# Rows of a layernorm written by ScalarE, experts' tokens turned an expert ahead, and a last batch finished by VectorE, in a two-layer fp32 kernel

## The chip, the cores and the metric

The kernel is one program on one core of a Trainium2 chip. The metric is the device time of one execution in microseconds. Three runs of the kernel before took 608.24, 608.26 and 608.61 us; their median is 608.26 us. The execution that the profiler recorded took 609.36 us; from its first to its last instruction, which is the span on which all rows below are dated, it took 607.6 us.

## The reference

Two layers work on x of 16 batches x 256 tokens x 128 features (4096 rows). Everything is fp32 in and out. Each layer normalises the rows, runs an attention and a feed-forward on the normalised rows, and adds the product of the two.

```
xn = layernorm(x)
s = windowed attention(xn)             # 16 heads of 8, window of 32 keys, softmax, @ W_out
g = silu(mixture of experts(xn))       # top-1 of 8 experts, capacity 641, 128 -> 512 -> 128, gelu
x = x + s * g
xn = layernorm(x)
s = causal attention(xn)               # 16 heads of 8, sum + exp(denom_bias), @ Wo.T + bo
g = silu(coupling network(xn))         # 3 cycles of a 4-layer net on 4096 rows, and a small net on means
x = x + s * g

layernorm(x) = (x - mean) / sqrt(var + 1e-5)
```

## The kernel before

Each engine has its own list of instructions, written by hand, and runs it in order; semaphores tie the lists together. Batches are taken in pairs of buffers (`par` 0 and 1). Rows are also counted in 8 chunks of 512 rows (two batches), each of four tiles of 128 rows.

The program has these stages, in order:

- Layer 0: layernorm of all rows, routing of the tokens, and the windowed attention of batches 0 to 7 (`windowed(0, HALF)`), while GpSimd scatters the tokens into DRAM by expert.
- The eight experts. Per expert, TensorE turns six tiles of 112 tokens (transposes, line 933), VectorE copies them to SBUF (1552), TensorE does the eight matmuls of the first layer ("up", 944), ScalarE the gelus (1234), TensorE the 24 matmuls of the second ("down", 952), and VectorE adds the bias (1557). SyncE's queue loads the two weight tiles of 256 KB (456, 457) and the tokens of 336 KB (460) two experts ahead, and stores the results (451). The first expert's transposes stand behind a wait for the last attention output that ScalarE takes out of PSUM (1110).
- The windowed attention of batches 8 to 15 (`windowed(HALF, B)`). GpSimd at the same time gathers the experts' rows (526), weighs them (532), multiplies with the attention (539) and adds to x (544). In its step n ScalarE takes queries and keys (1082, 1085), does the exponentials of the two halves of batch n (`probs`, 1103 and 1105), spreads values (1096), and the tanh of a chunk (1062). VectorE takes maxima (1430), shifts (1437), turns the probabilities (1445), divides (1412 to 1423), and for a chunk does the gate (1338), the statistics (1315, 1319) and, for layer 1's layernorm, `normalise` (1326): XN = (X - mean) * inverse root. The inverse root is GpSimd's (505, 507). TensorE turns the normalised chunks (676) and ScalarE keeps them (`keep_new`, 1056).
- The coupling network of layer 1 (TensorE 988, 995, 1002, 1006, with ScalarE's gelus and tanhs, VectorE's updates). Its start still holds the statistics and normalise of chunks 5 to 7.
- Layer 1's causal attention (batches 0 to 15, three steps in flight), then the tail: for the last batch ScalarE copies the values' sums and the denominators out of PSUM (1186, 1187), VectorE inverts the denominators (1514 to 1522), GpSimd multiplies (`scale`, 612), TensorE projects (891), ScalarE copies the output (1193), and GpSimd adds the bias, gates and adds to x (`finish`: 617, 621, 627); SyncE stores (484).

The order of the work around the change is thus the order of the calls in each engine's list. The VectorE list of a late step of the second windowed attention has, behind `shift(n, par, 1)`:

```
if begin and c >= 0:
    if c >= 2:
        normalise(1, c - 2)
    gate(c)
    if c >= 1:
        statistics(1, c - 1)
```

## Time and profile before

| what | value |
|---|---|
| median of three runs | 608.26 us |
| profiled execution, its own time | 609.36 us |
| its span, first to last instruction | 607.6 us |
| TensorE matmuls busy | 504.8 us, 83% |
| VectorE busy | 447.2 us, 74% |
| ScalarE busy | 401.8 us, 66% |
| GpSimd busy | 248.3 us, 41% |
| experts | 109 to 209 us |
| second windowed attention | 210 to 303 us |
| coupling network | 303 to 385 us |
| causal attention and tail | 385 to 603 us |

The shares of busy time are averages over these stages, which have different limits. The chain of waits, followed back from the last instruction, gives each stretch to the engine that ended last there: by engine it holds TensorE for 47% of the span, VectorE for 25%, GpSimd for 8% and ScalarE for 7%. Rows of the timeline merge neighbouring instructions of one line; an idle time and what ended it stand in brackets.

### The profile page before, as it was taken

Reading aid. Unit: us, or ns where it says so; the run is one execution under the profiler, and the core shown is the slowest. Engines: PE = TensorE matmul, PEld = TensorE weight load, DVE = VectorE, ACT = ScalarE, POOL = GpSimd, SP = SyncE. Lnnn points to the kernel's source line nnn. Section 1 sums busy time; section 2 is a strip of 40 time slices with the busy share of each in tenths; the row PEclk is TensorE's granted clock in tenths of the full one; section 3 lists DMA queues with packets and bytes.
Section 4 is the critical chain, followed back from the end, with each engine's and each line's share of the span. In section 5 each row is a group of like instructions: output and inputs, shape, how many; then the busy total and the mean of one; then the engine's idle time right before and its main releaser. Section 6 shows DMA issues by size and latency. Waiting matters only on the chain.

```text
span 607.6 us, 19724 instructions
## 1 busy us (share of the span) xinstructions
PE 504.8 (83%) x8006; PEld 350.6 (58%) x8006; DVE 447.2 (74%) x857; ACT 401.8 (66%) x1157; POOL 248.3 (41%) x258
## 2 busy tenths in 40 slices
PE   3979976889898878676699997798999989999872
PEld 2957765677677667565532223455666656666551
DVE  6699996121112159899898888989999999999970
ACT  1269992323422489676487779688888888887850
POOL 5327720000000068886440000545566666667533
PEclk9999996799999979877699999799999999999987
DMA  9511130024322111110055520000000000000000
GB/s 275 156 50 56 54 103 2 1 81 126 114 81 81 47 46 38 29 33 6 2 120 123 109 64 1 2 3 2 12 11 18 9 9 9 9 11 15 11 11 26
DMA packets 27422, 29.68 MB, mean 49 GB/s; under 512 B 4833, under 2 KB 19170, under 8 KB 27362
## 3 DMA queue, kind: packets, MB, share of 16 engines
q1 hardware_dynamic: 25314, 24.64, 15.3%
q0 software_dynamic: 2048, 4.20, 2.4%
q8 instruction: 43, 0.70, 0.5%
q14 instruction: 17, 0.14, 0.1%
HBM read 12.84 MB, written 9.70 MB: 37 GB/s over the span
## 4 chain that ended last, share of the span: by engine, by line
PE 47%; DVE 25%; issue 10%; POOL 8%; ACT 7%; DMA 1%; DVEq 0%; POOLq 0%; ACTq 0%
PE ps L879 12%; PE ps L952 7%; PE ps L856 7%; DVE MX L1494 5%; DVE BIG L1505 5%; PE ps L944 4%; POOL BIG L526 4%; PE ps L988 3%; ACT BIG L1234 3%; DVE BIG L1445 3%; PE ps L684 2%; DVE MX L1430 2%; DVE XN L1326 2%; PE ps L1006 2%; PE ps L764 2%
## 5 line engine op out<-in xcount | busy, mean ns | idle before, releaser
L1172 ACT ACTIVATE PRS<-ps,MX 128x32 f32<-128x32 f32 (+5 forms) x384 | 103.6, 431 | 17.0 <-DVE MX L1494 16.9
L1494 DVE TENSOR_REDUCE MX<-ps 128x4 f32<-128x512 f32 (+7 forms) x128 | 92.1, 739 | 15.3 <-PE ps L862 15.3
L856 PE MATMUL ps<-kz,qy 64*128 64x384 f32 (+7 forms) x512 | 86.0, 449 | 5.0 <-POOL qy L594 2.7
L526 POOL DMA_INDIRECT BIG<-y_rows,SLOT x32 | 31.0, 968 | 141.7 <-DMA y_rows<-GATES 132.9
L1234 ACT ACTIVATE BIG<-ps,b 128x336 f32<-128x336 f32 x64 | 33.2, 541 | 56.0 <-PE ps L944 54.3
L1557 DVE TENSOR_TENSOR GATES<-ps,b 112x384 f32<-112x384 f32 x16 | 8.9, 558 | 82.9 <-PE ps L952 82.9
L879 PE MATMUL ps<-BIG,Vbd 128*32 128x256 f32 (+7 forms) x1024 | 55.7, 295 | 16.8 <-DVE BIG L1505 16.8
L1505 DVE STREAM_TRANSPOSE BIG<-PRS 128x512 f32<-128x512 f32 (+2 forms) x96 | 61.3, 665 | 0.0
L1172 ACT ACTIVATE XNS<-ps,MX 128x256 f32<-128x256 f32 (+1 forms) x128 | 47.6, 518 | 15.7 <-DVE MX L1494 15.7
L856 PEld LDWEIGHTS ps<-kz,qy 64*128 64x128 f32 x512 | 41.6, 190 | 22.4 <-issue 14.8
L879 PE MATMUL ps<-BIG,cf 128*32 128x256 f32 (+7 forms) x1024 | 52.4, 290 | 0.0
L952 PE MATMUL ps<-BIG 128*112 128x128 f32 x384 | 43.9, 274 | 6.1 <-ACT BIG L1234 6.1
L592 POOL TENSOR_TENSOR kz<-qkT,cf 128x512 f32<-128x512 f32 x16 | 16.7, 1042 | 78.6 <-ACT qkT L1161 78.6
L879 PEld LDWEIGHTS ps<-BIG,Vbd 128*32 128x32 f32 x1024 | 27.0, 110 | 37.5 <-issue 17.3
L952 PEld LDWEIGHTS ps<-BIG 128*112 128x112 f32 x384 | 42.3, 177 | 10.3 <-issue 5.3
L1430 DVE TENSOR_REDUCE MX<-ps 128x16 f32<-128x1024 f32 x32 | 38.1, 1192 | 7.4 <-PE ps L752 7.4
L944 PE MATMUL ps<-BIG 128*128 128x336 f32 x128 | 39.6, 464 | 4.0 <-DVE BIG L1552 2.3
L517 POOL DMA_INDIRECT xin_rows<-XN,SLOT x32 | 31.4, 980 | 25.5 <-DVE SLOT L1401 16.0
L603 POOL TENSOR_TENSOR Vbd<-GATES,cf 128x1024 f32<-128x1024 f32 x16 | 34.6, 2160 | 11.5 <-ACT GATES L1180 11.5
L752 PEld LDWEIGHTS ps<-kz,qy 64*128 64x128 f32 x512 | 36.9, 205 | 2.9 <-ACT qy L1085 1.9
L1445 DVE STREAM_TRANSPOSE BIG<-PRS 128x896 f32<-128x896 f32 (+1 forms) x32 | 36.7, 1148 | 2.2 <-ACT PRS L1105 1.8
L752 PE MATMUL ps<-kz,qy 64*128 64x128 f32 (+1 forms) x512 | 37.0, 289 | 1.4 <-ACT qy L1085 1.4
(160 smaller groups left out, 1133.7 us busy)
## 6 DMA issues: line engine op xcount, KB each, us to landing
BIG<-BIG SPq DMA_DIRECT2D x48, 128.0 KB, 2.3
BIG<-in_L_ffn_W_dram SPq DMA_DIRECT2D x16, 256.0 KB, 3.5
xin_rows<-zeros SPq DMA_DIRECT2D x1, 2688.0 KB
BIG<-xin_rows SPq DMA_DIRECT2D x8, 336.0 KB, 4.8
y_rows<-GATES SPq DMA_DIRECT2D x8, 336.0 KB, 2.9
X<-in_L_attn_x_dram SPq DMA_DIRECT2D x4, 512.0 KB, 6.3
out_dram<-OB SPq DMA_DIRECT2D x16, 128.0 KB, 1.8
b<-in_L_ffn_b_dram SPq DMA_DIRECT2D x1, 512.0 KB, 4.9
```

Source lines behind the costliest of these rows:

```text
L526: pool.indirect_dma_start(G[:, t, :], None, y_rows, bass.IndirectOffsetOnAxis(SLOT[:, t:t + 1], 0)).then_inc(gathered[c], 16)
L752: last = pe.matmul(both, q, kz[r:r + 64, par, :, k0:k0 + kn], start=False, stop=True, skip_group_check=True, tile_position=(r, 0))
L856: pe.matmul(both, q, kz[r:r + 64, par, :, 0:kn], start=(at == 0), stop=False, skip_group_check=True, tile_position=(r, 0))
L879: last = pe.matmul(psO[32 * g:32 * g + 32, part * S + q0:part * S + S], w, PT1[:, par, g, kb, q0:S], start=first and part == 0, stop=True, ...
L944: pe.matmul(PS[1 + (k % 4) // 2][:, k % 2, 0:C2], W1s[:, par, P * f:P * f + P], EBT[:, par, C2 * h:C2 * h + C2], start=True, stop=True).th ...
L952: t = pe.matmul(PS[3][0:ER, h, D * i:D * i + D], HT[:, f, at:at + ER], W2s[:, par, f, :], start=(f == 0), stop=(f == FC - 1))
L1172: last = act.activation(PR1[slot][:, to:to + kn], PS[slot][:, i, src:src + kn], ACT.Exp, bias=MX1[:, slot, j, i, g:g + 1])
L1234: act.activation(HT[:, f, C2 * h:C2 * h + C2], PS[1 + (k % 4) // 2][:, k % 2, 0:C2], ACT.Gelu, bias=b1[:, ds(FC * e + f, 1)]).then_inc(moe ...
L1430: dve.tensor_reduce(MX[:, u, :], PS[u][:, :, :].rearrange("p g (j k) -> p (g j) k", k=64), AX.X, ALU.max, negate=True).then_inc(A.largest_ ...
L1445: dve.transpose(PT0[:, par, :, 224 * u:224 * u + 224 + 32 * u], PR[:, u, :, 32 - 32 * u:S]).then_inc(A.turned, 1)
L1494: a = dve.tensor_reduce(MX1[:, slot, j, :, :], PS[slot][:, :, at:at + 2 * kn].rearrange("p i (g k) -> p i g k", g=2), AX.X, ALU.max, negat ...
L1505: a = dve.transpose(PT1[:, par, :, 0:j + 1, 32 * j:32 * j + 32], PR1[slot][:, 2 * at:2 * at + 4 * kn].rearrange("p (g k q) -> p g k q", g= ...
```

## The change

There are three parts, in different stages.

1. Experts. The transposes of expert e + 1 are issued behind the "up" matmuls of expert e (`turn_tokens`), and VectorE's copies of them ahead of the bias additions of expert e (`keep_tokens`). The first expert's transposes stand ahead of the last projection of the first windowed attention. From the second expert on, SyncE's queue issues the load of the tokens ahead of the two loads of weights.
2. Layer 1's `normalise` of chunks 0 to 5 is done by ScalarE as Identity(RS * X + NM), four activations of 128x128 a chunk, with NM = -mean * RS. GpSimd makes NM with two more small operations in each `inverse_root` of layer 1, and signals `scale` behind them. Chunks 6 and 7 stay with VectorE.
3. Tail. For batch 15 ScalarE copies only the denominators; VectorE multiplies straight from PSUM, and after the projection adds the bias from PSUM, gates and adds to x; ScalarE's last output copy and GpSimd's last `scale` and `finish` go. In the last step one group of batch 14's value matmuls stands behind the last scores.

```diff
@@ -453,12 +455,15 @@
...
             def expert(e, par, age, left):
                 after(sp, moe["down"], 2 * e - 2)
-                sp.dma_start(W1s[:, par, :], w1_dram[:, ds(e * FF, FF)]).then_inc(experts_in[par], 16)
-                sp.dma_start(W2s[:, par, :, :], w2_dram[:, ds(e * FC, FC), :]).then_inc(experts_in[par], 16)
                 if age == 0:
+                    sp.dma_start(W1s[:, par, :], w1_dram[:, ds(e * FF, FF)]).then_inc(experts_in[par], 16)
+                    sp.dma_start(W2s[:, par, :, :], w2_dram[:, ds(e * FC, FC), :]).then_inc(experts_in[par], 16)
                     sp.wait_ge(scattered, 16 * TILES)
                 sp.dma_start(EB[:, par, :, :], xin_view[:, ds(e, 1), :, :].rearrange("r a i d -> r (a i) d")
                              ).then_inc(rows_in[par], 16)
+                if age:
+                    sp.dma_start(W1s[:, par, :], w1_dram[:, ds(e * FF, FF)]).then_inc(experts_in[par], 16)
+                    sp.dma_start(W2s[:, par, :, :], w2_dram[:, ds(e * FC, FC), :]).then_inc(experts_in[par], 16)
                 if age:
                     store(e - 1, 1 - par)
...
             def keep(n, par, age, left):
-                sp.wait_ge(L1.fin_ready, n + 1)
+                if left:
+                    sp.wait_ge(L1.fin_ready, n + 1)
+                else:
+                    sp.wait_ge(L1.last_steps, 3)
                 sp.dma_start(out_dram[:, ds(2 * n, 2), :], OB[:, par, :, :]).then_inc(stored[par], 16)
...
                 pool.wait_ge(m["stats"], c + 1)
                 pool.tensor_scalar(VE[:, c, :], MV[:, c, :, 1], EPS, None, ALU.add).then_inc(m["shifted"], 1)
                 pool.wait_ge(m["shifted"], c + 1)
-                pool.tensor_tensor(RS[:, c, :], VE[:, c, :], powc[:, :], ALU.pow).then_inc(m["scale"], 1)
+                if i == 0:
+                    pool.tensor_tensor(RS[:, c, :], VE[:, c, :], powc[:, :], ALU.pow).then_inc(m["scale"], 1)
+                else:
+                    pool.tensor_tensor(RS[:, c, :], VE[:, c, :], powc[:, :], ALU.pow).then_inc(m["root"], 1)
+                    pool.tensor_scalar(NM[:, c, :], MV[:, c, :, 0], -1.0, None, ALU.mult).then_inc(m["minus"], 1)
+                    pool.wait_ge(m["root"], c + 1)
+                    pool.wait_ge(m["minus"], c + 1)
+                    pool.tensor_tensor(NM[:, c, :], NM[:, c, :], RS[:, c, :], ALU.mult).then_inc(m["scale"], 1)
...
                 if not left:
                     scale(n - 1, 1 - par)
                     finish(n - 2, par)
-                    scale(n, par)
                     finish(n - 1, 1 - par)
-                    finish(n, par)
...
+                    if not left and not begin:
+                        turn_tokens(0, 0)
                     if not left:
                         project(A, w_out0, n, par)
...
-                        if u in A.KEYS_AT and age:
+                        if u in A.KEYS_AT and age and (left or u < 4):
                             values(n - 1, 1 - par, u)
                         if u == 4 and left:
                             v(n + 1, 1 - par)
                     if not left:
+                        values(n - 1, 1 - par, 4)
                         project(n - 2, par)
...
+            def turn_tokens(e, par):
+
+                pe.wait_ge(rows_in[par], arrived(e, par))
                 after(pe, moe["cols"], 2 * e)
                 for i in range(ET):
                     t = pe.transpose(PS[0][:, i // 3, ER * (i % 3):ER * (i % 3) + ER], EB[:, par, i, :],
                                      const["ident"][0:ER, 0:ER])
                     if i % 3 == 2:
                         t.then_inc(moe["turned"], 1)
-                pe.wait_ge(experts_in[par], 2 * arrived)
+
+            windowed(0, HALF)
+
+            def expert(e, par, age, left):
+
+                pe.wait_ge(experts_in[par], 2 * arrived(e, par))
                 for f in range(FC):
                     for h in (0, 1):
...
+                if left:
+                    turn_tokens(e + 1, 1 - par)
                 for h in (0, 1):
                     pe.wait_ge(moe["gelu"], 8 * e + 8)
...
+            def normalise(c):
+                m = norm[1]
+                act.wait_ge(m["scale"], c + 1)
+                for t in range(CT):
+                    a = act.activation(XN[:, CT * c + t, :], X[:, CT * c + t, :], ACT.Identity,
+                                       bias=NM[:, c, t:t + 1], scale=RS[:, c, t:t + 1])
+                a.then_inc(m["rows"], 1)
...
                         keep(n - 2, par)
                     if left:
                         spread(n + 1, 1 - par)
+                    if begin and n >= HALF + 4:
+                        normalise(n - HALF - 4)
                     probs(n, par, 1)
                     if begin and n >= HALF + 1:
                         tanh_of(n - HALF - 1)
@@ -1139,8 +1173,10 @@
                         keep(n - 1, 1 - par)
...
                         tanh_of(7)
+                        normalise(4)
                         keep_new(2)
                         keep_new(3)
+                        normalise(5)
                         keep_new(4)
                     if not left:
                         keep(n, par)
...
                     act.wait_ge(A.pv_made, n + 1)
                     after(act, A.o_ready, n - 1)
                     act.activation(OS[:, par, 0:S], psO[:, 0:S], ACT.Copy)
+                    act.activation(OS[:, par, S:2 * S], psO[:, S:2 * S], ACT.Identity, bias=ebias[:, 0:1]).then_inc(A.sums_kept, 1)
+
+                def keep_last_sums(n, par):
+
+                    act.wait_ge(A.pv_made, n + 1)
                     act.activation(OS[:, par, S:2 * S], psO[:, S:2 * S], ACT.Identity, bias=ebias[:, 0:1]).then_inc(A.sums_kept, 1)
                 def keep_out(n, par):
@@ -1208,9 +1249,8 @@
                             keep_sums(n - 1, 1 - par)
                     if not left:
                         keep_out(n - 2, par)
-                        keep_sums(n, par)
+                        keep_last_sums(n, par)
                         keep_out(n - 1, 1 - par)
-                        keep_out(n, par)
...
@@ -1457,8 +1497,6 @@
                     shift(n, par, 1)
                     c = n - HALF - 2
                     if begin and c >= 0:
-                        if c >= 2:
-                            normalise(1, c - 2)
                         gate(c)
                         if c >= 1:
                             statistics(1, c - 1)
@@ -1474,7 +1512,6 @@
                     if not left and begin:
                         statistics(1, 5)
                         gate(6)
-                        normalise(1, 4)
                     if not left:
                         for part in range(4):
                             divide(A, n, par, part)
...
+                def finish_last(n, par):
+
+                    dve.wait_ge(A.inverses_made, n + 1)
+                    dve.wait_ge(A.o_ready, n)
+                    dve.tensor_tensor(oT[:, par, :], psO[:, 0:S], RD[:, par, :], ALU.mult).then_inc(A.o_ready, 1)
+
+                    c = Chain(dve, A.last_steps)
+                    rows = SG[:, par, 0:2, :]
+                    dve.wait_ge(A.fin_ready, n - 1)
+                    dve.wait_ge(A.out_made, n + 1)
+                    c.link(dve.tensor_tensor(rows, psX[:, 0:S].rearrange("p (t d) -> p t d", d=D),
+                                             bo[:, :].unsqueeze(1).broadcast_to([P, 2, D]), ALU.add))
+                    c.link(dve.tensor_tensor(rows, rows, XN[:, 2 * n:2 * n + 2, :], ALU.mult))
+                    dve.wait_ge(stored[par], 16 * (n // 2))
+                    dve.tensor_tensor(OB[:, par, :, :], X[:, 2 * n:2 * n + 2, :], rows, ALU.add).then_inc(A.last_steps, 1)
...
                             invert(n, par, part)
+                        finish_last(n, par)
...
-            def expert(e, par, age, left):
+            def keep_tokens(e, par):
                 for h in (0, 1):
                     dve.wait_ge(moe["turned"], 2 * e + h + 1)
                     after(dve, moe["up"], 8 * e - 8)
                     dve.tensor_copy(EBT[:, par, C2 * h:C2 * h + C2], PS[0][:, h, 0:C2]).then_inc(moe["cols"], 1)
+
+            def expert(e, par, age, left):
+                if age == 0 and par == 0:
+                    keep_tokens(e, par)
+                if left:
+                    keep_tokens(e + 1, 1 - par)
                 after(dve, y_stored[par], 16 * (e // 2) if isinstance(e, int) else even(e, par))
                 for h in (0, 1):
@@ -1611,8 +1672,6 @@
                         c = first_chunk + h
                         dve.scalar_tensor_tensor(XN[:, CT * c:CT * c + CT, :].rearrange("p t d -> p (t d)"), UT[:, c, :], 1.0,
                                                  U[:, c, :], ALU.add, ALU.mult).then_inc(f["gate"], 1)
-                if (step, p, k, s) == ("load", 0, 0, 1):
-                    normalise(1, 5)
```

TensorE's list at the handover from the first windowed attention to the experts, before (`w_out,oT` is the projection of batch 7, `cf,BIG` the transposes of an expert, 128x336 its up and 112x128 its down matmuls):

```order
L772 MATMUL ps<-BIG,cf 32x32 x4
L717 MATMUL ps<-w_out,oT 128x128 x2
L933 MATMUL ps<-cf,BIG 128x112 x6
L944 MATMUL ps<-BIG 128x336 x8
L952 MATMUL ps<-BIG 112x128 x24
L933 MATMUL ps<-cf,BIG 128x112 x6
L944 MATMUL ps<-BIG 128x336 x8
L952 MATMUL ps<-BIG 112x128 x24
```

The same place now:

```order
L785 MATMUL ps<-BIG,cf 32x32 x4
L950 MATMUL ps<-cf,BIG 128x112 x6
L730 MATMUL ps<-w_out,oT 128x128 x2
L966 MATMUL ps<-BIG 128x336 x8
L950 MATMUL ps<-cf,BIG 128x112 x6
L976 MATMUL ps<-BIG 112x128 x24
L966 MATMUL ps<-BIG 128x336 x8
L950 MATMUL ps<-cf,BIG 128x112 x6
```

The transposes have moved ahead of the last projection, and from between down and up to between up and down.

ScalarE's list in step 13 of the windowed attention, before (`kz`, `qy` take keys and queries, `Vbd` spreads the values of batch 14, the 128x64 row is batch 13's second half, `XN<-BIG` the tanh of a chunk):

```order
L1110 ACTIVATE BIG<-ps 128x256
L1096 ACTIVATE Vbd<-ps 32x32x8 x4
L1103 ACTIVATE PRS<-ps,MX 128x64 x4
L1105 ACTIVATE PRS<-PRS 128x4x192
L1062 ACTIVATE XN<-BIG 128x512
```

And now:

```order
L1142 ACTIVATE BIG<-ps 128x256
L1128 ACTIVATE Vbd<-ps 32x32x8 x4
L1088 ACTIVATE XN<-X,NM,RS 128x128 x4
L1135 ACTIVATE PRS<-ps,MX 128x64 x4
L1137 ACTIVATE PRS<-PRS 128x4x192
L1094 ACTIVATE XN<-BIG 128x512
```

The four new activations stand between the spreading of values and the exponentials of the second half.

## Rows read from the trace of the kernel before

**Rows 1.** Timeline of one expert (start us, us, engine line op out<-in):
```profile
129.96 5.49 PE L952 MATMUL ps<-BIG 128*112 128x128 f32 x48 [0.72 <-ACT BIG L1234]
135.29 0.74 PE L933 MATMUL ps<-cf,BIG 112*128 112x112 f32 x6
...
136.22 0.37 SPq L451 DMA_DIRECT2D y_rows<-GATES  x1
...
136.60 4.78 PE L944 MATMUL ps<-BIG 128*128 128x336 f32 x16 [0.56 <-DVE BIG L1552]
136.87 0.36 SPq L456 DMA_DIRECT2D BIG<-in_L_ffn_W_dram  x1
...
137.96 0.35 SPq L460 DMA_DIRECT2D BIG<-xin_rows  x1
142.18 5.49 PE L952 MATMUL ps<-BIG 128*112 128x128 f32 x48 [0.80 <-ACT BIG L1234]
```

**Rows 2.** Lines 456 (first weights) and 460 (tokens) by themselves, eight transfers each:
```profile
DMA to landing us min/median/max: 2.9/3.4/3.5
...
DMA to landing us min/median/max: 3.3/4.8/5.7
```

**Rows 3.** Timeline at the handover to the first expert:
```profile
109.03 0.39 ACT L1110 ACTIVATE BIG<-ps 128x256 f32<-128x256 f32 x1 [6.10 <-PE ps L717]
...
110.98 6.19 PE L944 MATMUL ps<-BIG 128*128 128x336 f32 x16
```

**Rows 4.** Timeline of steps 13 and 15 of the second windowed attention:
```profile
271.63 0.93 ACT L1103 ACTIVATE PRS<-ps,MX 128x64 f32<-128x64 f32 x4
...
272.43 0.86 ACT L1105 ACTIVATE PRS<-PRS 128x768 f32<-128x768 f32 x1
...
274.01 1.20 DVE L1445 STREAM_TRANSPOSE BIG<-PRS 128x1024 f32<-128x1024 f32 x1
...
275.14 0.39 DVE L1423 TENSOR_TENSOR oT<-ps,RD 128x256 f32<-128x256 f32 x1
...
290.04 0.86 ACT L1105 ACTIVATE PRS<-PRS 128x768 f32<-128x768 f32 x1
...
294.96 1.20 DVE L1445 STREAM_TRANSPOSE BIG<-PRS 128x1024 f32<-128x1024 f32 x1
```

**Rows 5.** Line 1326 alone from 257 to 292 us (us, busy and count, granted clock, DMA):
```profile
257.00:292.00 35.00, 5.88 (x16) 0.75 0.07 17
```

**Rows 6.** Groups by shape (busy us, mean ns of one; idle before):
```profile
L1172 ACT ACTIVATE PRS<-ps,MX 128x128 f32<-128x128 f32 x64 | 18.9, 415 | 0.2 <-DVE MX L1494 0.2
L1082 ACT ACTIVATE kz<-ps,cf 128x256 f32<-128x256 f32 x32 | 13.6, 486 | 12.1 <-PE ps L709 12.1
...
L507 POOL TENSOR_TENSOR RS<-VE,powc 128x4 f32<-128x4 f32 x16 | 17.0, 1063 | 1.3
...
L505 POOL TENSOR_SCALAR VE<-MV 128x4 f32<-128x4 f32 x16 | 4.1, 254 | 16.2 <-DVE MV L1319 16.2
```

**Rows 7.** Timeline from the attention into the coupling network:
```profile
304.14 0.42 ACT L1110 ACTIVATE BIG<-ps 128x256 f32<-128x256 f32 x1
...
308.50 1.92 DVE L1326 TENSOR_SCALAR XN<-X,MV,RS 128x128 f32<-128x128 f32 x4
...
311.26 0.25 ACT L1255 ACTIVATE GA<-ps,sc 128x12 f32<-128x12 f32 x1
```

**Rows 8.** Timeline of the tail:
```profile
594.14 0.38 ACT L1186 ACTIVATE XTS<-ps 128x256 f32<-128x256 f32 x1 [6.29 <-PE ps L879]
...
595.79 0.45 DVE L1522 STREAM_TRANSPOSE RD<-RC 128x256 f32<-128x256 f32 x1
...
597.09 0.71 PE L891 MATMUL ps<-w_out,oT 128*128 128x128 f32 x4 [2.38 <-POOL oT L612]
...
597.90 0.72 POOL L621 TENSOR_TENSOR GATES<-GATES,XN 128x256 f32<-128x256 f32 x1 [0.18 <-POOL GATES L617]
...
602.03 0.38 SPq L484 DMA_DIRECT2D out_dram<-OB  x1
```

More of the change, by code:

```diff
@@ L291, in two_blocks @@
         RS = sb("RS", [P, CHUNKS, CT])
+        NM = sb("NM", [P, CHUNKS, CT])
         GATES = sb("GATES", [P, 4 * CT * D])
@@ L370, in two_blocks @@
                 for i, own in enumerate((("half", "logits", "logits_kept"),
-                                         ("weighted", "product", "tanh", "gated", "added", "rows")))]
+                                         ("weighted", "product", "tanh", "gated", "added", "rows", "root", "minus")))]
         route = {s: sem(f"r_{s}") for s in ("vec", "shifted", "exp", "onehot", "counts", "tail", "slots")}
@@ L923, in causal, with arrived @@
                     each_late(pe, step)
-            windowed(0, HALF)
-            def expert(e, par, age, left):
-                arrived = 16 * (e // 2 + 1) if isinstance(e, int) else even(e, par) + 16
-                pe.wait_ge(rows_in[par], arrived)
+            def arrived(e, par):
+                return 16 * (e // 2 + 1) if isinstance(e, int) else even(e, par) + 16
+            def turn_tokens(e, par):
+                pe.wait_ge(rows_in[par], arrived(e, par))
                 after(pe, moe["cols"], 2 * e)
@@ L1488, in causal @@
                 A = L1
+                psO, psX = PS[3][:, 0, :], PS[3][:, 1, :]
                 def largest(n, par, u):
@@ L1545, in _ @@
             windowed(0, HALF)
-            def expert(e, par, age, left):
+            def keep_tokens(e, par):
                 for h in (0, 1):
```

1 line of the change is left out of this document (added).

## The prediction

> **What bounds the kernel now.** I read the page's busy shares and its chain of waits first: no engine is full, and the chain changes hands from stage to stage, so each of the three parts is priced in its own stage. They are far apart and their gains add up; between them the coupling network and the causal attention only shift.
>
> *Experts.* The timeline of one expert [rows 1] shows a ring. The down matmuls end at 129.96 + 5.49 = 135.45 us. Behind them TensorE turns the next tokens (135.29, 0.74 us), VectorE copies, and the first up matmul starts at 136.60: 1.15 us in which TensorE does no product. The ups run 4.78 us to 141.38, at ScalarE's pace, and TensorE then waits 0.80 us for the last gelu before the downs at 142.18. The next six gaps between down and up read 1.1 to 1.2 us too. So the transposes lie on the path where they are, and a hole of 0.80 us lies 5 us away.
>
> *Second windowed attention, late steps.* Here VectorE is the engine that is never idle, and its line 1326 stands in the chain of waits of steps 12 to 15. What the reader is to see in the timeline [rows 4] is how close ScalarE follows: in step 13 its exponentials end at 272.43 + 0.86 = 273.29 and VectorE's turn of them starts at 274.01, 0.7 us later. In step 15 the distance is 294.96 - 290.90 = 4.1 us; in steps 12 and 14 the same two rows stand 2.5 and 3.2 us apart.
>
> *Tail.* One thing after another [rows 8]: copy, three small VectorE steps, GpSimd, projection, copy, and then GpSimd's two `finish` of three 0.72 us steps each, in line, until the last store is issued at 602.03.
>
> **Part 1, experts.** Seven gaps of 1.15 us go: 8.05 us. The six transposes take 0.74 us and are put into the 0.80 us hole [rows 1]; I charge 0.3 us in all for spilling over. VectorE's copies (two) then lie beside the downs, where VectorE is idle, and its bias additions behind them are not later, since the transposes precede the downs. At the handover the first transposes went behind ScalarE's copy, which ends at 109.42, and the ups began at 110.98 [rows 3]. Now they and their copies are done beside VectorE's last division and the projection, and the ups follow the copy at once: 1.5 us less. The first expert's tokens landed long before.
>
> What is late next are the tokens. Down ends at T = 135.45; SyncE issues the store at 136.22, the first load at 136.87 (T + 1.4) and, third, the tokens at 137.96 [rows 1]. They are for the expert after the next. Before, they had until T + 12 us; now they are wanted where the ups end, T + 4.8. The change therefore issues them first, at T + 1.4. A transfer in that place, the 256 KB of line 456, landed in 3.5 us here and in 2.9 to 3.5 over all eight; the tokens, third in line, in 3.3 to 5.7 [rows 2]. In this expert line 456 landed at 140.4 and the tokens at 143.7, 592 KB later, so the 80 KB more that the tokens have cost about 0.4 us: I take 3.9 us. Bounds: 3.3 and 5.7. The stall is landing - 3.4, here 0.5 us, and hits experts 2 to 7, six times: 2.9 us. The weights behind have 11 us more. Sum of part 1: -8.05 - 1.5 + 0.3 + 2.9 = -6.3 us.
>
> **Part 2, normalise on ScalarE.** VectorE loses 16 operations of line 1326 in steps 12 to 15, 5.88 us [rows 5], four groups of 1.1, 1.1, 1.6 and 2.1 us, and 1.2 us of waiting for GpSimd's root ahead of the first. ScalarE gains four activations a chunk. None with two pointer operands stands in the trace. One alone with a bias pointer and 128 columns took 0.415, and a scale pointer makes 0.486 out of the 0.42 of a plain copy of 256 columns [rows 6, 7], so 0.49 for one alone and 1.95 for four as upper bound; four in a run of 64 columns took 0.93 [rows 4], the lower one. With their overlap I take 1.6 us. No table load is added, as Identity runs between exponentials already. GpSimd gets two operations on 128x4: between 0.25 (line 505) and 1.06 (line 507, a power) each [rows 6]; I take 0.25, near the plain arithmetic, some 0.6 us a chunk with waits. The root was ready at least 1 us before ScalarE comes to it, so this costs nothing in the steps.
>
> The new operations stand ahead of `probs(n, 1)`, behind which the probabilities' turn on VectorE waits, and ScalarE does not idle there. So in each step the turn comes earlier by the smaller of two numbers: VectorE's gain so far plus what it lost, or the gain so far plus the distance above less 1.6. Step 12: min(2.3, 2.5 - 1.6) = 0.9. Step 13: min(0.9 + 1.1, 0.9 + 0.7 - 1.6) = 0. Step 14: min(1.6, 3.2 - 1.6) = 1.6. Step 15: min(1.6 + 2.1, 1.6 + 4.1 - 1.6) = 3.7. ScalarE has hardly a pause left in this, so I count 3.3 us at the last turn. Of 7.1 us that VectorE sheds less than half arrives.
>
> Then chunk 5. Its normalise leaves VectorE (1.1 us) where VectorE waits anyway, for the root at 308.50 [rows 7]. On ScalarE it stands ahead of `keep_new(4)` and of the last attention copy (304.14), behind which GpSimd's product, ScalarE's first gelus and the mean network's tanh (311.26, on which VectorE's coupling waits) are all in line, without a pause worth 1.6 us. Chunk 4's is hidden in a wait of 3 us. So 1.6 us is given back: part 2 brings -3.3 + 1.6 = -1.7 us.
>
> By the Trainium skill (ScalarE: Activation LUTs, What ACT_TABLE_LOAD costs) an ACTIVATE with a bias pointer takes 280 ns + 0.833 ns per column, a further pointer adds 93 ns and neighbours overlap by 93 ns. An estimate from this page is 1.64 us a chunk; the sum by it would be the same within 0.1 us a chunk.
>
> **Part 3, tail.** New order from 594.14 [rows 8]: without the first copy everything is 0.28 us earlier, and the inverses end at 595.79 + 0.45 - 0.28 = 595.96. VectorE's product takes 0.39 (the same operation, oT, in rows 4), the projection 0.71: 597.1. Three VectorE operations of the same size, 0.39 each and 0.07 for each wait, end at 598.5, and the store follows, where it was issued at 602.03. `finish` of batch 14 on GpSimd starts at 595.2 now and ends at 597.8 (three steps of 0.72 with 0.18 between), so its store is out first. -3.5 us; bounds -2.9 (VectorE's operations at GpSimd's 0.72 each would add 1.3, which I halve) and -3.8. The value matmuls moved behind the last scores change nothing: VectorE is busy with earlier turns when those scores come.
>
> **Sum.** -6.3 - 1.7 - 3.5 = -11.5 us. Against the profiled execution's own 609.36 that is 597.9; the median of the runs lies 1.1 us below it, so I forecast 596.8 us.
>
> **Rivals.**
> A. *Tokens in time and VectorE's gain kept.* The tokens land in 3.3 us, as their fastest did [rows 2], no stall: part 1 is -9.2. The four activations take nearer 1.0 us: every step gains 0.6 more or the full VectorE time, part 2 is -4.0. Together -16.7: 591.6 us. For it: the other transfer in that place took at most 3.5. Against: the tokens are larger and the store goes ahead of them.
> B. *ScalarE becomes the bound.* Four activations at 1.95 and waits for `scale`, with GpSimd's operations at 1.06 each, put 2.7 us more on step 14 and 15 together and 1.5 on the rest; part 2 becomes +2.5: 601.0 us. For it: the 0.7 us of step 13. Against: the wide distances of the others.
> The Trainium skill (ScalarE: Activation LUTs, Rules for kernel authors) advises VectorE, not ScalarE, for additions and products, which is what this part undoes. Here the trace has 1.1 us a chunk on VectorE for some 1.6 on ScalarE, so the rule would bear rival B.
> C. *Tokens at their old median.* Landing 4.8: stall 1.4 x 6 = 8.4, part 1 only -0.8: 602.2 us.
> D. *Slower: tokens always late.* The same mechanism, placed at every expert from the second on. All else is worth -9.25 - 1.7 - 3.5 = -14.4, so from a stall of 2.4 us, a landing of 5.8 us, the kernel is slower than before. At 6.4 us it is 18 - 14.4 = +3.6: 611.9 us. For it: 5.7 us was seen, with 512 KB ahead. Against: these now stand behind.
> That the transposes stay where they were is excluded by the new order of the list.
>
> **How the numbers follow.** Forecast (593.5 to 599.5) 0.50, A 0.20, B 0.18, C 0.08, D 0.04. The range reaches from A to C: 591.0 to 602.5. A measurement of this kernel tells about 0.2% (1.2 us) from no change. Faster 0.95: all but D and a sliver between C and D; same 0.01; slower 0.04.
>
> **What would show it.** Experts: the first up matmul within 0.1 us of the last down, transposes between ups and downs, a period of 11.1 us plus a stall, and the wait ahead of line 950 named as the load of xin_rows; the first ups 1.5 us behind the last windowed projection less than before. Attention: `XN<-X,NM,RS` x4 near 1.6 us, VectorE's turns now waiting for ScalarE in steps 12 and 13, steps of 9.8 us instead of 10.2 to 10.7, and ScalarE's first gelu later against the last projection. Tail: the 7.9 us from 594.14 to the last store's issue become 4.4. I am wrong if the token load lands later than 4.5 us after its issue, if an activation takes over 0.5 us in the run, or if TensorE's granted clock in the late steps, 0.75 in rows 5, moves by more than 0.1.

## The result, and the profile after

The kernel after takes 599.11 us (median of four runs, 598.67 to 601.67) against 608.25 us before. The ratio is 0.9861, with a 95% interval of 0.9832 to 0.9889: 8.5 us less, between 6.8 and 10.2 (the medians lie 9.1 us apart). The forecast was 596.8 us, in a range of 591.0 to 602.5: the time is inside, and three quarters of the forecast gain are there. The profiled execution took 601.67 us (span 599.8), 7.7 us less than that of before. That the time is so near is in part luck. The stalls for the tokens cost 7.1 us instead of 2.9, and moving `normalise` gave nothing instead of 1.7; the rest of part 1 gave 3.3 us more than forecast.

The page's chain of waits after, shares by engine. TensorE holds 50%, VectorE 20% where it held 25%, ScalarE 10% where it held 7%, and DMA, 1% before, now has 5%:

```profile
PE 50%; DVE 20%; ACT 10%; issue 9%; DMA 5%; POOL 4%; SPq 0%; DVEq 0%; ACTq 0%; POOLq 0%
```

Waits of the kernel after (who waited, for whom: us, times, longest). These answer the DMA's and ScalarE's shares:

```profile
PE ps L950 <- DMA BIG<-xin_rows: 8.4, 6, 1.8
...
DVE BIG L1485 <- ACT PRS L1137: 6.9, 6, 1.9
```

Line 950 is the transposes of the tokens (933 before), line 462 their load (460), line 1485 VectorE's turn of the probabilities (1445), line 1088 the new activations. TensorE waits six times for the tokens, 8.4 us in all. Line 462 alone says why:

```profile
DMA to landing us min/median/max: 3.1/4.5/4.9
```

The timeline after, at the handover and through the first two experts (start us, us, engine line op out<-in):

```profile
108.46 0.38 ACT L1142 ACTIVATE BIG<-ps 128x256 f32<-128x256 f32 x1 [5.59 <-PE ps L730]
108.89 2.53 PE L966 MATMUL ps<-BIG 128*128 128x336 f32 x8 [0.56 <-ACT BIG L1142]
...
111.72 2.53 PE L966 MATMUL ps<-BIG 128*128 128x336 f32 x8 [0.30 <-ACT BIG L1274]
...
114.96 5.50 PE L976 MATMUL ps<-BIG 128*112 128x128 f32 x48
...
120.30 4.69 PE L966 MATMUL ps<-BIG 128*128 128x336 f32 x16
...
121.81 0.36 SPq L462 DMA_DIRECT2D BIG<-xin_rows  x1
...
126.38 0.79 PE L950 MATMUL ps<-cf,BIG 112*128 112x112 f32 x6 [1.40 <-DMA BIG<-xin_rows]
...
127.01 5.41 PE L976 MATMUL ps<-BIG 128*112 128x128 f32 x48
...
132.25 2.14 PE L966 MATMUL ps<-BIG 128*128 128x336 f32 x7
```

Against [rows 1] the gap between down and up is gone: ups start at 120.30 and 132.25 where the last down ends. In its place stands a new hole between ups and downs. The tokens are issued at 121.81 and landed 4.5 us later; the ups had ended at 124.99. Against [rows 3] the first ups come 0.43 us behind the start of the copy instead of 1.95, 1.5 us less as forecast, and all sixteen then end at 114.25, 5.4 us after they began, instead of after 6.2. What ends 0.5 us sooner ahead of that is the projection itself: the same four matmuls (lines 717 and 730) take 0.71 us instead of 1.22, now that TensorE has the transposes to do ahead of them where it waited 1.90 us before.

The tail after, same view, where [rows 8] had 7.9 us from the first copy to the last store's issue. The stores' row is three issues merged; the last ends at 589.42 + 6.19 = 595.61 and begins some 0.4 us earlier:

```profile
590.70 0.47 ACT L1228 ACTIVATE XTS<-ps,ebias 128x256 f32<-128x256 f32 x1 [6.30 <-PE ps L894]
...
592.55 0.42 DVE L1567 TENSOR_TENSOR oT<-ps,RD 128x256 f32<-128x256 f32 x1
...
593.03 0.71 PE L906 MATMUL ps<-w_out,oT 128*128 128x128 f32 x4 [1.77 <-DVE oT L1567]
...
594.77 0.43 DVE L1577 TENSOR_TENSOR OB<-X,GATES 128x256 f32<-128x256 f32 x1
```

```profile
589.42 6.19 SPq L492 DMA_DIRECT2D out_dram<-OB  x3
```

That is 4.5 us from 590.70 to 595.2: 3.4 us less.

### The profile page after: what moved, and what is told of

It reads as the page before. It is cut to its first block, busy times and chain, and to the rows that moved or that the text cites. A ratio compares the mean times of both kernels' runs of the same rounds, so it can differ in the third digit from the quotient of the medians.

```text
span 599.8 us, 19748 instructions
## 1 busy us (share of the span) xinstructions
PE 502.5 (84%) x8006; PEld 348.9 (58%) x8006; DVE 445.2 (74%) x837; ACT 409.3 (68%) x1179; POOL 249.5 (42%) x270
## 4 chain that ended last, share of the span: by engine, by line
PE 50%; DVE 20%; ACT 10%; issue 9%; DMA 5%; POOL 4%; SPq 0%; DVEq 0%; ACTq 0%; POOLq 0%
PE ps L894 12%; PE ps L976 7%; PE ps L871 7%; DVE MX L1532 5%; DVE BIG L1543 5%; DMA BIG<-xin_rows 5%; PE ps L1012 4%; DVE BIG L1485 2%; PE ps L777 2%; PE ps L1030 2%; PE ps L697 2%; PE ps L1026 2%; PE ps L785 2%; PE ps L1019 2%; ACT Vbd L1128 2%
## 5 line engine op out<-in xcount | busy, mean ns | idle before, releaser
L966 PE MATMUL ps<-BIG 128*128 128x336 f32 x128 | 37.9, 448 | 0.9 <-ACT BIG L1142 0.6
L1607 DVE COPY BIG<-ps 128x336 f32<-128x336 f32 x16 | 7.4, 502 | 41.8 <-PE ps L950 41.8
```

The lines of the kernel that those rows point to most:

```text
L966: pe.matmul(PS[1 + (k % 4) // 2][:, k % 2, 0:C2], W1s[:, par, P * f:P * f + P], EBT[:, par, C2 * h:C2 * h + C2], start=True, stop=True).th ...
```

## The experiments

Times are medians. The runs of before beside them had medians of 607.6 to 608.8 us. To set stages apart, I also read from each trace the start of VectorE's last bias addition of the experts (call it Y; 208.54 before, 203.00 after) and count the later stages from there: to the last `oT` product of the second windowed attention ("last product"), and to the coupling's first AB operation ("AB").

**Each part alone.** Three kernels, each the kernel before with one of the three parts of the change (the helpers of the others stand unused).

> The kernel before with the experts' part of the change alone (tokens turned an expert ahead, token loads first). Theory, from the trace of the changed kernel: -5.6 us, because every expert from the second on still waits 0.8 to 1.7 us for its tokens. Rival, my forecast's terms: -6.3 us. If part 1 carried more than that (over 7.5 us), another part of the change would have to cost time.

Measured: 604.37 us, ratio 0.9921 (0.9893 to 0.9949): -4.8 us, between -6.5 and -3.1, which holds the theory's -5.6 and the forecast's -6.3. The trace shows the same six waits for the tokens, 8.1 us. Behind the first and longest of them, 1.88 us, the downs ran at a lower clock and took 7.05 us instead of 5.41, so this one execution (605.68 us, 1.3 above the median) gains less in the experts than the kernel after.

> The kernel before with the rows of chunks 0 to 5 normalised by ScalarE and nothing else. Theory: +0 to +2 us. The activations stand ahead of the second half's exponentials, TensorE waits longer for them, and the matmuls behind each such pause run at the lower clock. Rival, my forecast's term: -1.7 us.

Measured: 608.59 us, ratio 1.0001 (0.9985 to 1.0017): nothing, within 1 us. In its trace the last product comes 91.60 us behind Y, but already the sixth product from the end was 0.7 us earlier than before, ahead of any changed step. Without that the steps gain 1.7 us, and at AB (102.15) 0.1 us is left. That is more at the last product than the kernel after will show below with its activations in the same place; why is answered in the part on the prediction.

> The kernel before with the last batch finished by VectorE and nothing else. Both the forecast and the trace of the changed kernel have -3.3 to -3.5 us. If it is under -2.5 or over -4.5 the tail is tied to what comes before it.

Measured: 604.69 us, ratio 0.9940 (0.9917 to 0.9964): -3.65 us, between -5.0 and -2.2.

The first and third ratios multiply to 0.9861, which is the ratio of the whole. So within these intervals the change is parts 1 and 3; part 2 is worth nothing as it stands. The reverse case, the kernel after with `normalise` given back to VectorE:

```diff
+                        if c >= 2:
+                            normalise(1, c - 2)
                         gate(c)
...
-                    if begin and n >= HALF + 4:
-                        normalise(n - HALF - 4)
                     probs(n, par, 1)
```

> The changed kernel with all of layer 1's normalise back on VectorE (parts 1 and 3 stay). Theory: faster than the changed kernel by 0 to 2 us, 597 to 599 us. Rival, my forecast: slower than it by 1.7 us, about 600.8 us. If the three parts add up, this run is the sum of the runs with part 1 and part 3 alone.

Measured: 600.70 us, ratio 0.9867 (0.9836 to 0.9898), against 0.9861 with it: the same, within about 3 us. The median is the rival's, the ratios lie only 0.4 us apart, and intervals this wide exclude neither the theory nor the rival. It is part 2 alone, above, that excludes a gain of 1.7 us.

**The tokens' place in the queue.** First the kernel after with SyncE's old order, weights ahead of tokens:

```diff
             def expert(e, par, age, left):
                 after(sp, moe["down"], 2 * e - 2)
+                sp.dma_start(W1s[:, par, :], ...)
+                sp.dma_start(W2s[:, par, :, :], ...)
                 ...
                 sp.dma_start(EB[:, par, :, :], xin_view[...])
-                if age:
-                    sp.dma_start(W1s ...), sp.dma_start(W2s ...)
```

> The changed kernel with the two weight loads again ahead of the token load, as before. Theory (the token load's landing is what the experts wait for): it is issued 1.1 us later and lands third, 4.6 to 5.7 us after its issue as before, so each of six experts waits about 1.5 to 2.2 us longer, +9 to +13 us against the changed kernel. Rival (the wait is not the transfer but the time its semaphore needs): within 1 us per expert, under +6 us.

Measured: 620.68 us, ratio 1.0201 (1.0164 to 1.0238): 21 us more than after, and 12 us more than before. More than any expectation. Its timeline in the second expert:

```profile
119.01 4.69 PE L963 MATMUL ps<-BIG 128*128 128x336 f32 x16
127.43 1.38 PE L947 MATMUL ps<-cf,BIG 112*128 112x112 f32 x6 [3.73 <-DMA BIG<-xin_rows]
128.60 7.49 PE L973 MATMUL ps<-BIG 128*112 128x128 f32 x48
```

Behind the pause of 3.73 us the same six transposes take 1.38 us instead of 0.79, and the same 48 downs 7.49 instead of 5.41. The window view gives the granted clock of the experts (us of the window, TensorE busy and count, granted clock, DMA share, GB/s), here and then for the kernel after, where TensorE also waits six times, for 0.9 to 1.8 us:

```profile
117.00:222.00 105.00, 85.29 (x501) 0.89 0.25 73
```

```profile
117.00:203.00 86.00, 76.82 (x516) 1.00 0.30 89
```

So a late load costs its lateness, and here 2.1 us of downs at a lower clock behind it. The six waits are 2.6 to 3.7 us long, 19.0 in all. Five of the six groups of downs behind them take 6.43 to 7.62 us, and the last, behind a wait of 2.58, takes 5.41 as usual. From ups to downs the six take 20.6 us more than 5.41 each, where the kernel after has 7.9 more, and the downs lose 8.1: together 20.8 us, and from the first bias addition to Y the trace is 20.9 us longer (105.97 against 85.12). This is the mechanism of the prediction's rival D, built.

Then the other direction. The tokens of expert e + 1 go to the buffer that is free once expert e - 1's are turned, so they can be loaded together with the weights of expert e, a whole expert earlier:

```diff
+            def tokens(e, par):
+                sp.dma_start(EB[:, par, :, :], xin_view[...]).then_inc(rows_in[par], 16)
             def expert(e, par, age, left):
                 after(sp, moe["down"], 2 * e - 2)
                 (both loads of weights, first)
+                if left:
+                    after(sp, moe["turned"], 2 * e)
+                    tokens(e + 1, 1 - par)
```

> The changed kernel with the tokens of expert e + 1 loaded when the weights of expert e are, an expert earlier (their buffer is free by then), behind the weights. Theory: the six waits of 1.30, 1.29, 1.72, 1.55, 1.15 and 0.84 us (ups to downs, against 5.41 us in the last expert) go, -7.9 us against the changed kernel, down matmuls 5.4 to 5.6 us behind the ups. Rival: the transposes do not fit into the pause before the downs and 0.5 us per expert stays, -4.5 us.

Measured: 594.40 us, ratio 0.9766 (0.9741 to 0.9792): 5.8 us less than the kernel after by the ratios, between the 7.9 of the theory and the 4.5 of the rival. Its timeline:

```profile
121.36 4.69 PE L969 MATMUL ps<-BIG 128*128 128x336 f32 x16
125.89 0.74 PE L953 MATMUL ps<-cf,BIG 112*128 112x112 f32 x6
126.77 5.49 PE L979 MATMUL ps<-BIG 128*112 128x128 f32 x48
132.10 4.69 PE L969 MATMUL ps<-BIG 128*128 128x336 f32 x16
```

No wait for a load is left; ups to downs is 5.41 us where the kernel after had 6.71, and the period is 10.74 us in this expert and at most 10.81 in the others. From the first bias addition to Y, seven periods and the 2.5 us between an expert's two additions, before took 87.74 us (120.80 to 208.54), after 85.12, this kernel 78.06. So the stalls of the kernel after cost 7.1 us in its own trace. The transposes fit, against the rival; in four experts TensorE still waits 0.22 us for ScalarE's gelus ahead of the downs.

**Where ScalarE's normalise stands.** The kernel after with the four activations behind the second exponential and the tanh instead of ahead of them:

```diff
-                    if begin and n >= HALF + 4:
-                        normalise(n - HALF - 4)
                     probs(n, par, 1)
                     if begin and n >= HALF + 1:
                         tanh_of(n - HALF - 1)
+                    if begin and n >= HALF + 4:
+                        normalise(n - HALF - 4)
```

> The changed kernel with ScalarE's four activations of a chunk moved behind the second half's exponentials and the tanh, instead of ahead of them. Theory (what cancels VectorE's gain is the exponentials' delay, and the lower clock behind it): 1 to 4 us faster than the changed kernel. Rival (ScalarE has too little time in a step, wherever they stand): no difference, since they then delay the keys and queries of the next step.

Measured: 599.48 us, ratio 0.9850 (0.9824 to 0.9877): by its time no difference from the kernel after. But the trace of the attention is different. VectorE's turn of the second half in steps 12 and 15:

```profile
256.57 1.25 DVE L1485 STREAM_TRANSPOSE BIG<-PRS 128x1024 f32<-128x1024 f32 x1 [0.22 <-ACT PRS L1137]
...
286.91 1.20 DVE L1485 STREAM_TRANSPOSE BIG<-PRS 128x1024 f32<-128x1024 f32 x1
```

Hardly a wait for ScalarE is left. Counted from Y, the four turns start at

| step | before | after | normalise late |
|---|---|---|---|
| 12 | 55.24 | 54.96 | 53.30 |
| 13 | 65.47 | 65.39 | 64.11 |
| 14 | 76.16 | 77.02 | 74.27 |
| 15 | 86.42 | 86.43 | 83.64 |
| last product | 93.99 | 93.49 | 91.20 |
| AB | 103.01 | 104.07 | 103.41 |

Of the 2.3 us by which the last product is earlier than in the kernel after, 0.7 are left at AB. TensorE's first matmuls of the network ran slower in this execution (the third group of line 1012 took 2.08 us); in the kernel below with the same late placement and the tokens ahead that group took 1.12 us, and from the last product to AB it needed 10.58 us, where this one needed 12.21.

The next kernel takes most of ScalarE's new work away instead and leaves it where the change put it. Only the last of the four activations of a chunk is done, so three quarters of layer 1's normalised rows are not written:

```diff
-                for t in range(CT):
+                for t in range(CT - 1, CT):
```

> The kernel after, but of the four activations of each chunk only the last is done (three of four tiles of layer 1's normalised rows keep what stood there, so the output differs). VectorE is as free as in the change and ScalarE has 0.4 us of new work a chunk instead of 1.65. Theory (the four activations ahead of the second exponential are what takes back VectorE's gain): the last turn of the second windowed attention comes 2.5 to 3.5 us earlier against the last expert (about 90.5 instead of 93.5 us behind it), the network starts 2 to 3 us earlier, and the time is 595 to 597 us against 599.1. Rival (the engines behind the turn give the gain back whatever ScalarE does): the last turn may come earlier, the first product of the network does not, and the time is 598.5 to 600 us.

Measured: 599.91 us, ratio 0.9870 (0.9806 to 0.9933). Its four runs spread from 595.4 to 602.6, so the time does not decide between the theory and the rival. In the trace the last product comes 91.00 us behind Y and AB 100.75: the last product is as early as with the late placement, and AB is 3.3 us earlier than after. The theory holds for the steps, and its rival, by which the network would not start earlier, fails in this trace; of these 3.3 us 1.6 are lost again in the network (last section).

**Both together, and the best place.** Tokens a whole expert ahead in all three: normalise behind the second exponential; normalise one step later ahead of the first exponential; and normalise with VectorE as before.

> Both: tokens loaded an expert earlier, and the activations behind the exponentials. If both theories hold, the sum of the two runs before this one, 587 to 590 us; with both rivals 594.5 us.

Measured: 591.06 us, ratio 0.9726 (0.9697 to 0.9756). Run beside the kernel with tokens ahead and normalise as in the change (0.9766), so 2.4 us less by the ratios, with intervals that overlap a little. In the traces AB is 101.39 us behind Y against 104.00, which is 2.6 less. The time missed the 587 to 590 us that the two theories give together: the tokens gave 5.8 us where 7.9 were expected.

```diff
                         stage(n + 2, par)
+                    if begin and n >= HALF + 5:
+                        normalise(n - HALF - 5)
                     probs(n, par, 0)
...
-                    if begin and n >= HALF + 4:
-                        normalise(n - HALF - 4)
+                    if begin and not left:
+                        normalise(3)
                     probs(n, par, 1)
```

> Tokens loaded a whole expert earlier, and ScalarE's normalise of chunk c placed one step later, ahead of the first exponential of a step instead of the second (chunk 3 ahead of the last step's second one). The kernel with normalise behind the second exponential took 591.06 us, the one with it ahead 594.4. Theory (any place off the second exponential's path keeps VectorE's gain): 590.5 to 592 us. Rival (ahead of the first exponential it delays VectorE's first turn by as much): 594 to 595 us.

Measured: 590.25 us, ratio 0.9705 (0.9673 to 0.9738).

> The kernel with the tokens loaded a whole expert earlier (beside the weights of the expert before), and layer 1's normalise left with VectorE as in the kernel before. Theory (normalise on ScalarE as put in the change earns nothing): within 1.2 us of 594.4 us, the time of the same kernel with normalise on ScalarE. Rival (it earns its forecast 1.7 us): 596.1 us or more.

Measured: 593.27 us, ratio 0.9743 (0.9692 to 0.9794): as fast as with normalise placed as in the change (594.40, 0.9766). By this pair, too, part 2 as put earns nothing. The two kernels with another place are 1.0 and 2.3 us lower than this one by the ratios, and the intervals overlap, so that ScalarE's normalise pays at a better place is likely and not settled. Both beat the kernel before by some 17 us and the kernel after by 8 to 9 us, and that is settled.

The traces, one execution of each kernel, counted from Y:

| who normalises, and where | kernels | last product | AB |
|---|---|---|---|
| VectorE | before, part 1 alone, part 3 alone, the two given back to VectorE | 93.7 to 94.1 | 102.7 to 103.2 |
| ScalarE, as in the change | after, tokens ahead, weights first, part 2 alone | 93.5, 93.4, 92.6, 91.6 | 104.1, 104.0, 103.2, 102.2 |
| ScalarE, behind the second exponential | normalise late, the same with tokens ahead | 91.2, 90.8 | 103.4, 101.4 |
| ScalarE, ahead of the first exponential | tokens ahead | 91.1 | 102.2 |

## Why the prediction was right or wrong

| term, us | forecast | measured |
|---|---|---|
| experts without stalls | -7.75 | -9.7 (87.74 to 78.06) |
| six stalls | +2.9 | +7.1 (78.06 to 85.12) |
| handover | -1.5 | -2.35 |
| the projection ahead of it | none | -0.5 |
| part 1 | -6.3 | -5.5 in the trace, -4.8 (-6.5 to -3.1) alone |
| part 2, attention steps | -3.3 | -0.5 at the last product |
| part 2, network's start | +1.6 | +1.6 |
| part 2 | -1.7 | +1.1 in the trace, 0.0 (-0.9 to +1.0) alone |
| part 3 | -3.5 | -3.4 in the trace, -3.65 (-5.0 to -2.2) alone |

**Part 1: right mechanism, two terms mis-sized.** The stall's step was "I take 3.9 us" for the landing. It was 4.5 (median of eight, 4.9 the longest; the bounds 3.3 and 5.7 held it). The fault lies in the working: I took the 3.5 us of the 256 KB transfer in that place and charged the 80 KB more with 0.4 us, read from two transfers that ended 3.3 us and 592 KB apart, side by side with others. Scaled by size as a whole, 3.5 x 336 / 256 is 4.6, which fits but was worked out afterwards. The median landing of these loads was 4.5 in the kernel with tokens ahead as well. The stall grows one for one with the landing, six times over, so 0.6 us of error made 3.6 of the 4.2 us by which the stalls were too short, and the rest seems to come from the loads' issue and TensorE's restart (6.71 - 5.41 = 1.30 in the second expert, where landing - 3.4 gives 1.1).

The other way, the period without a stall is 10.74 us where I had 11.1: from the start of the downs to that of the next ups it has 5.33 us where before had 6.64, 1.3 us less rather than 1.15, and the hole of 0.80 us ahead of the downs shrank too, since the transposes fill it and ScalarE's gelus, started as early as before, are met at 5.41 us instead of 5.58. At the handover, 6.50 us from the copy's start (108.46) to the first downs (114.96), where before had 8.85 (109.03 to 117.88): the 1.5 us of waiting as forecast, and 0.8 more since the sixteen ups ran in 5.4 us instead of 6.2. The projection ahead of the copy gave another 0.5 us (0.71 instead of 1.22) that the forecast had not. The three parts in the trace, -5.5 + 1.1 - 3.4, make the 7.8 us by which the span of the profiled execution is shorter.

**Part 2: the recurrence missed TensorE, and a wait for GpSimd.** Step 13, forecast with no gain, had 0.1 us. Steps 12, 14 and 15, forecast 0.9, 1.6 and 3.3 to 3.7, had 0.3, -0.9 and 0.0. The failed step is the one that let ScalarE's part of a step move as a block with "the distance above less 1.6". ScalarE is not free to: its spread of the values stands behind TensorE, which stands behind ScalarE's own second exponential of the step before. The rows of the kernel after, from the activations of step 13 to the last chunk that VectorE gates ahead of the turn of step 15:

```profile
265.03 1.65 ACT L1088 ACTIVATE XN<-X,NM,RS 128x128 f32<-128x128 f32 x4 [1.07 <-POOL NM L522]
...
268.39 1.25 DVE L1485 STREAM_TRANSPOSE BIG<-PRS 128x1024 f32<-128x1024 f32 x1 [1.11 <-ACT PRS L1137]
268.41 0.61 PE L753 MATMUL ps<-maskw,ident 64*128 64x512 bf16 x2 [2.94 <-ACT PRS L1137]
268.82 1.91 PE L765 MATMUL ps<-kz,qy 64*128 64x128 f32 x16
...
273.43 1.53 PE L785 MATMUL ps<-BIG,cf 128*32 128x256 f32 x24
...
275.10 1.53 ACT L1128 ACTIVATE Vbd<-ps 32x256 f32<-32x256 f32 x4 [2.32 <-PE ps L785]
276.66 1.65 ACT L1088 ACTIVATE XN<-X,NM,RS 128x128 f32<-128x128 f32 x4
...
280.02 1.25 DVE L1485 STREAM_TRANSPOSE BIG<-PRS 128x1024 f32<-128x1024 f32 x1 [1.87 <-ACT PRS L1137]
280.04 0.61 PE L753 MATMUL ps<-maskw,ident 64*128 64x512 bf16 x2 [3.87 <-ACT PRS L1137]
...
284.44 1.28 POOL L554 TENSOR_TENSOR BIG<-BIG 128x512 f32<-128x512 f32 x1 [2.72 <-ACT BIG L1142]
...
284.54 1.73 DVE L1378 SCALAR_TENSOR_TENSOR XN<-XN,BIG 128x512 f32<-128x512 f32 x1
```

And the rows of the kernel before that answer them, at 278 and 289 us:

```profile
278.22 1.54 ACT L1096 ACTIVATE Vbd<-ps 32x256 f32<-32x256 f32 x4
...
289.08 1.27 POOL L539 TENSOR_TENSOR BIG<-BIG 128x512 f32<-128x512 f32 x1 [4.82 <-ACT BIG L1110]
289.11 2.09 DVE L1326 TENSOR_SCALAR XN<-X,MV,RS 128x128 f32<-128x128 f32 x4
```

Read them as a chain. In step 13 ScalarE comes to the activations 1.07 us before GpSimd has made NM, and waits; the forecast had put this at nothing ("this costs nothing in the steps"). So its 0 for this step came out without the step being right. The wait and the activations hold the exponential back by 2.7 us together. TensorE, whose next scores go where that exponential still reads, pauses 2.94 us (at the same place before it did not pause); then it runs at half clock (line 765 takes 1.91 us where it took 1.05 there before, line 785 1.53 instead of 1.00). So the values that ScalarE spreads are ready late: the spread begins 6.71 us behind the turn of step 13 (275.10 - 268.39), where before it began 4.21 us behind it (278.22 - 274.01 in [rows 4]). ScalarE sits idle 2.32 us, then does the 1.65 us of normalise, and the next turn waits 1.87. The distance that I had counted as slack was room that TensorE needed. Step 12 fell short in the same way: ahead of its activations ScalarE waited 2.04 us for TensorE.

How much of this is the clock, two kernels with the same activations in the same place show. The weights-first kernel has the same wait for NM (1.07 us) and the same pause, and its scores ran at full clock:

```profile
287.99 0.39 PE L750 MATMUL ps<-maskw,ident 64*128 64x512 bf16 x2 [2.94 <-ACT PRS L1134]
288.21 1.05 PE L762 MATMUL ps<-kz,qy 64*128 64x128 f32 x16
```

ScalarE's spread then waited 1.46 us instead of 2.32, and from turn to turn this step took 10.78 us, where the kernel after took 11.63. In part 2 alone TensorE paused 1.98 us at this place, went on at full clock, and the step took 10.58 us (before: 10.69). So most of the 0.9 us that step 14 lost against before is the lower clock's, and the gain of 1.6 us that the forecast gave it does not come in either case: at 10.58 it is 0.1.

That the place costs, and not ScalarE's load alone, is shown by the three kernels with the same 1.65 us a chunk in another place: their last product comes 2.8 to 3.2 us earlier than before, and in the four with the place of the change 0.5 to 2.4 us. The single activation in the old place has 3.0.

Step 15 has a second error. I took the four groups of line 1326 as 1.1, 1.1, 1.6 and 2.1 us that all go. The 2.09 us group ran beside a GpSimd product that had started 0.03 us earlier and took 1.27; elsewhere the same four operations take 1.1. With them gone, the next VectorE operation meets the same GpSimd product: line 1378 takes 1.73 us instead of 0.68. The delay was not line 1326's to give; 1.0 us of the 2.1 stays. The Trainium skill (SBUF — State Buffer, SBUF: two separate sides) has GpSimd and some VectorE operations, those with two SBUF inputs among them, take a shared pair of ports exclusively for a whole instruction, with the one that starts first going first. The trace agrees: in both places GpSimd started first and lost nothing (1.27 and 1.28 us), and VectorE lost 1.0 us.

The other terms of part 2 held. Four activations took 1.65 us where 1.6 was taken, and the granted clock of the late steps, which the prediction watched, was 0.78 against 0.75. At the network's start 1.6 us was to be given back, and from the last product to AB the kernel after needs 10.58 us where before had 9.02. The rival B was near in time (601.0), but only a part of its mechanism was there: ScalarE did wait for `scale`, once in the steps, 1.07 us. Its prices were not: four activations took 1.65 us and not 1.95, and GpSimd's two new operations mostly 0.24 and 0.20, not 1.06.

**Part 3: as forecast.** VectorE's product and three steps took 0.42 to 0.43 each where 0.39 was taken; 4.5 us against 4.4 in all. The value matmuls moved behind the last scores changed nothing that I can see.

Rivals A (tokens in time) and D (always late) were both built: A's first half is the kernel with tokens a whole expert ahead, D the one with the weights first. The point from which D makes the kernel slower was put at a landing of 5.8 us, without the clock. In the weights-first kernel 8.1 us of the loss are the clock's, which no term of the prediction had; where the point lies with it was not measured.

## What to carry to other kernels

When a load becomes the last thing waited for, multiply the error of its landing by the times it repeats before trusting the sum, and look for a free buffer one iteration earlier as well as for a better place in the queue: that was worth another 6 us here. Between two rows of one engine the distance is slack only if nothing that a third engine makes from the first row is wanted inside it; follow the chain through all engines once around the loop, and ask of each new operation whether its own input is there yet. An operation's duration beside a port neighbour is not what its removal gives: take the duration of the same operation standing alone.

## What the runs showed of the hardware that was not expected

TensorE's pauses have a second price, and the length of the pause alone does not tell whether it is paid. In the experts of the kernel after, behind waits of 0.9 to 1.8 us, the granted clock stayed at 1.00. In the kernel with part 1 alone a wait hardly longer was followed by half clock (1.2 of 2.4 GHz) for the first microseconds of the downs, 1.6 us lost; in the weights-first kernel a wait of 2.58 us was followed by none. The two, in this order:

```profile
126.95 0.86 PE L941 MATMUL ps<-cf,BIG 112*128 112x112 f32 x6 [1.88 <-DMA BIG<-xin_rows]
127.60 7.05 PE L967 MATMUL ps<-BIG 128*112 128x128 f32 x48
```

```profile
205.75 0.80 PE L947 MATMUL ps<-cf,BIG 112*128 112x112 f32 x6 [2.58 <-DMA BIG<-xin_rows]
206.39 5.41 PE L973 MATMUL ps<-BIG 128*112 128x128 f32 x48
```

In the attention the same pause of 2.94 us was followed by half clock in the kernel after (1.91 us for 1.05) and by full clock in the weights-first one. The other five waits of the weights-first kernel, 2.61 to 3.73 us, were all followed by slower downs. So a load that is late by two microseconds may cost more than its lateness, and the same pause need not cost the same each time.

The clock can also fall without a pause. The same 66 us of the coupling network, by the window view (us of the window, TensorE busy and count, granted clock, DMA share, GB/s): first the kernel before, then the one with tokens ahead and normalise ahead of the first exponential.

```profile
311.60:377.80 66.20, 62.61 (x202) 1.00 0.34 74
```

```profile
298.40:367.90 69.50, 65.49 (x202) 0.95 0.32 69
...
310.00:320.00 10.00, 10.00 (x20) 0.66 0.70 150
```

In ten microseconds in which TensorE was busy throughout, the clock was 0.66, and the network took 3.3 us longer. The two other kernels profiled beside this one (normalise with VectorE; one activation of four) took 69.4 and 69.5 us as well, at 0.95. From AB to the end of the span these three need 294.3 to 294.4 us, and the seven others that have part 3 need 291.8 to 293.1. The traces don't say why; the longest wait of TensorE in the 12 us ahead of it was 0.88 us, and the transfers alone are not the cause, since the kernel before has ten microseconds with the same DMA share, 0.70, at 1.00. It is one reason why differences of 2 to 3 us between kernels stay unsettled here, though most stages that a change does not touch agree to a few tenths when counted inside a trace.
